# Operand parts interleaved in each head's 32 rows: six stack transfers of 256 KB in place of twenty-four of 64 KB, and a reordered set-up

**Profiler page.** The page is one execution under the profiler, slowest core; times in us unless marked ns, Lnnn a source line. Parts: engine busy times, 40 slices in busy tenths (PEclk is TensorE's granted clock), DMA queues, the critical chain, the costliest instruction groups (busy, mean ns, idle before and its releaser), DMA issues. The chain is left out here.

```text
span 1492.6 us, 31773 instructions
## 1 busy us (share of the span) xinstructions
PE 1262.9 (85%) x10601; PEld 841.2 (56%) x10601; DVE 1071.2 (72%) x2409; ACT 953.1 (64%) x1484; POOL 908.7 (61%) x1448
## 2 busy tenths in 40 slices
PE   2478989989989989998899998983399999999974
PEld 2244555655555555555555555542277777777643
DVE  4256877787797797697698698641566666667897
ACT  1035776666676676576677666551288887878776
POOL 2014656558867867767777867766404555565576
PEclk9558989989999898899899899785699999999998
DMA  3546563645545663544645544001355666664453
GB/s 56 68 63 79 93 96 92 81 100 88 107 100 93 114 88 101 95 90 106 97 104 100 105 79 80 22 18 43 113 192 201 214 240 222 225 234 152 128 155 106
DMA packets 114154, 169.44 MB, mean 114 GB/s; under 512 B 16101, under 2 KB 64151, under 8 KB 108874
## 3 DMA queue, kind: packets, MB, share of 16 engines
q1 hardware_dynamic: 103626, 149.43, 44.7%
q0 software_dynamic: 9088, 16.94, 4.1%
q10 hardware_dynamic: 1280, 1.05, 0.4%
HBM read 78.83 MB, written 38.97 MB: 79 GB/s over the span
## 5 line engine op out<-in xcount | busy, mean ns | idle before, releaser
L778 DVE TENSOR_REDUCE maxima<-pair 128x2 f32<-128x512 f32 (+1 forms) x768 | 492.9, 683 | 166.2 <-PE pair L971 163.6
L635 ACT ACTIVATE probs<-pair 128x1024 f32<-128x1024 f32 x384 | 392.5, 1022 | 128.8 <-PE pair L960 124.4
L503 POOL TENSOR_SCALAR_AFFINE_SELECT probs<-probs 128x512 f32<-128x512 f32 (+1 forms) x384 | 301.5, 792 | 270.7 <-ACT probs L635 267.4
L952 PE MATMUL pair<-k_stack,q_stack 24*128 24x256 f32 (+1 forms) x2048 | 234.0, 326 | 82.6 <-DVE maxima L778 33.5
L952 PEld LDWEIGHTS pair<-k_stack,q_stack 24*128 24x128 f32 x2048 | 161.1, 201 | 196.0 <-DVE maxima L778 114.4
L1365 POOL DMA_INDIRECT y_dram<-y_row,xin x156 | 154.0, 987 | 153.2 <-DVE y_row L1511 114.0
L960 PE MATMUL pair<-q_stack,k_stack 25*128 25x128 f32 (+1 forms) x2048 | 234.7, 330 | 3.9 <-ACT probs L635 3.9
L1546 DVE TENSOR_TENSOR h_lo<-h,h_hi 128x512 fp32r<-128x512 f32 x220 | 164.8, 753 | 86.2 <-ACT h_hi L1428 86.0
L1010 PE MATMUL pair<-probs,v_aug 128*32 128x512 f32 (+1 forms) x2048 | 217.7, 548 | 0.0
L971 PE MATMUL pair<-causal,ident_bf 128*128 128x256 bf16 (+1 forms) x768 | 192.6, 336 | 0.0
L960 PEld LDWEIGHTS pair<-q_stack,k_stack 25*128 25x128 f32 x2048 | 160.5, 205 | 8.1 <-ACT probs L635 4.3
(11 more groups left out here) (204 smaller groups left out, 2457.7 us busy)
## 6 DMA issues: line engine op xcount, KB each, us to landing
w_block<-w_dram SPq DMA_DIRECT2D x39, 1024.0 KB, 5.0
q_stack<-part_hi SPq DMA_DIRECT2D x256, 64.0 KB
k_stack<-part_hi SPq DMA_DIRECT2D x256, 64.0 KB
xin<-xs_dram SPq DMA_DIRECT2D x39, 260.0 KB, 4.6
q_stack<-part_lo SPq DMA_DIRECT2D x128, 64.0 KB
k_stack<-part_lo SPq DMA_DIRECT2D x128, 64.0 KB
w_block<-y_dram SPq DMA_DIRECT2D x16, 512.0 KB, 4.2
w_dram<-fw_hi SPq DMA_DIRECT2D x9, 512.0 KB, 3.2
```

What stands on the lines that cost most here:

```text
L503: nc.gpsimd.affine_select(out=v, in_=v, compare_op=ALU.is_ge, fill=0.0, base=0, pattern=[[0, v.shape[1]], [1, P]], channel_multiplier=-1). ...
L635: nc.scalar.activation(probs[s // 6][:, s % 6].rearrange("p b q -> p (b q)"), exp_pair[:].rearrange("p b q -> p (b q)"), ACT.Exp, scale=SC ...
L778: nc.vector.reduce_max(dst, src, AX.X).then_inc(max_done, 1)
L952: mm(max_bank[(c + b) % 3][:, a * w:(a + 1) * w], q[r, g, at:at + P], k[r, g, m * T:m * T + w], start=(a == 0), stop=False, skip_group_che ...
```

**Timings so far.**

| what | value |
|---|---|
| median of 3 runs | 1497.32 us (1493.37 to 1499.99) |
| profiled execution | 1494.36 us, span 1492.6 us |
| PE busy | 1262.9 us (85%) |
| DVE busy | 1071.2 us (72%) |
| ACT busy | 953.1 us (64%) |
| POOL busy | 908.7 us (61%) |
| data moved by DMA | 169.44 MB, mean 114 GB/s |

**Computes.**

```python
def _L0_attn_ref(x, q1_w, q2_w, k1_w, k2_w, v_w, c_w, lambda_q1, lambda_k1, lambda_q2, lambda_k2):
    ...
    q1 = heads(q1_w, hs); q2 = heads(q2_w, hs); k1 = heads(k1_w, hs); k2 = heads(k2_w, hs)
    v = heads(v_w, 2 * hs)
    att1 = jnp.einsum('bhqd,bhkd->bhqk', q1, k1) * scale
    att2 = jnp.einsum('bhqd,bhkd->bhqk', q2, k2) * scale
    att1 = jax.nn.softmax(jnp.where(causal, att1, neg), axis=-1)
    att2 = jax.nn.softmax(jnp.where(causal, att2, neg), axis=-1)
    lam1 = jnp.exp(jnp.sum(lambda_q1 * lambda_k1, axis=-1))
    lam2 = jnp.exp(jnp.sum(lambda_q2 * lambda_k2, axis=-1))
    lam = (lam1 - lam2 + LAMBDA_INIT)[None, :, None, None]
    att = att1 - lam * att2
    y = jnp.einsum('bhqk,bhkd->bhqd', att, v)
    ...
```

**Patch.** The parts of a head are interleaved: part r of channel d lies in row 4d + r of the head's 32 rows. So a part goes with one DMA of 256 KB from all 128 partitions of `part_hi` or `part_lo` to every fourth partition of a stack, 6 DMAs for a sequence in place of 24 of 64 KB, with the same bytes. Row 4d + 3 is filled once, with 0 in q and -1 in k, by eight DMAs of 256 KB on the scalar queue in place of four memsets of `k_stack` on GpSimd; row 31 takes the shift. The max matmuls read 31 rows in place of 24, the exp matmuls 32 in place of 25. In the set-up the four projection weights and the first input load first, VectorE splits them first, and TensorE waits for each group of weights only at its first use; the value weights are split after the first input, and the lambdas are computed inside step 0.

```diff
-    ROWS = 3 * HS
+    ROWS = 4 * HS - 1
...
-    STACK_IN = 16 * 3 * UNITS
+    STACK_IN = 16 * 3
...
             for i, name in enumerate(("q1_w", "q2_w", "k1_w", "k2_w")):
                 sp.dma_start(w_raw[:, i, :], t[name]).then_inc(weights_in, 16)
-            sp.dma_start(x_in[0][:], x_t[0]).then_inc(x_in_loaded[0], 16)
-            sp.dma_start(vw[:].rearrange("p h d -> p (h d)"), t["v_w"]).then_inc(weights_in, 16)
-            sp.dma_start(cw[:], t["c_w"].rearrange("(k p) n -> p k n", p=P)).then_inc(weights_in, 16)
+                if i == 1:
+                    sp.dma_start(x_in[0][:], x_t[0]).then_inc(x_in_loaded[0], 16)
+            sp.dma_start(vw[:].rearrange("p h d -> p (h d)"), t["v_w"]).then_inc(vw_in, 16)
+            sp.dma_start(x_in[1][:], x_t[1]).then_inc(x_in_loaded[1], 16)
+            sp.dma_start(cw[:], t["c_w"].rearrange("(k p) n -> p k n", p=P)).then_inc(cw_in, 16)
...
             def spread_high(n, j):
...
-                if j == 1 and n < 4:
-                    sp.wait_ge(stack_set, n + 1)
                 stack = (q_stack, k_stack)[j][n % 4]
                 for r in ((0, 2), (0, 1))[j]:
-                    for u in range(UNITS):
-                        at = 32 * u + HS * r
-                        sp.dma_start(stack[at:at + HS].bitcast(F32), part_hi[j][32 * u:32 * u + 32].bitcast(F32)
-                                     ).then_inc(stack_in[j][n % 4], 16)
+                    sp.dma_start(stack[r:P:4].bitcast(F32), part_hi[j][:].bitcast(F32)
+                                 ).then_inc(stack_in[j][n % 4], 16)
...
-                for u in range(UNITS):
-                    at = 32 * u + HS * r
-                    sp.dma_start(stack[at:at + HS].bitcast(F32), part_lo[j][32 * u:32 * u + 32].bitcast(F32)
-                                 ).then_inc(stack_in[j][n % 4], 16)
+                sp.dma_start(stack[r:P:4].bitcast(F32), part_lo[j][:].bitcast(F32)).then_inc(stack_in[j][n % 4], 16)
...
+            nc.gpsimd.memset(zero_rows, 0.0).then_inc(fills_ready, 1)
+            nc.gpsimd.memset(minus_rows, -1.0).then_inc(fills_ready, 1)
...
-            for i in range(4):
-                nc.gpsimd.memset(k_stack[i][:].bitcast(F32), -1.0).then_inc(stack_set, 1)
...
-            act.wait_ge(setup_dve, SETUP)
-            nc.scalar.activation(lam_sum[:], lam_sum[:], ACT.Exp).then_inc(lam_exp, 1)
+            act.wait_ge(fills_ready, 2)
+
+            def fill_stack(i):
+                act.dma_start(q_stack[i][3:P:4].bitcast(F32), zero_rows).then_inc(stack_set[i], 16)
+                act.dma_start(k_stack[i][3:P:4].bitcast(F32), minus_rows).then_inc(stack_set[i], 16)
...
             for n in range(2):
+                fill_stack(n)
+            for n in range(2):
                 high_x(n)
                 high_part(n, 0)
                 save_v(n)
                 high_part(n, 1)
             high_x(2)
+            for i in range(2, 4):
+                fill_stack(i)
...
-            link(nc.vector.memset(y_two[:], 0.0))
+            nc.vector.memset(y_two[:], 0.0)
             for i in range(4):
-                link(nc.vector.memset(v_aug[i][:], 0.0))
-                link(nc.vector.memset(v_aug[i][:, :, :, DV:DV + 1], 1.0))
-            dve.wait_ge(weights_in, 96)
+                nc.vector.memset(v_aug[i][:, :, :, DV:DV + 1], 1.0)
+                nc.vector.memset(v_aug[i][:, :, :, DV + 2:32], 0.0).then_inc(v_set, 1)
+            dve.wait_ge(weights_in, 64)
...
             for n in range(2):
                 low_x(n)
+                if n == 0:
+                    split_values()
                 low_part(n, 0)
...
-                    if s == 2 and i == 0:
+                    if s == 1 and i == 0:
+                        sum_lambdas()
+                    if s == 5 and i == 0:
+                        set_lambdas()
+                    if s == 8 and i == 0:
                         route.set_up_dve(dve)
...
-            pe.wait_ge(consts_ready, 2)
+            pe.wait_ge(consts_ready, 1)
```

More of the change, by code:

```diff
@@ L235, in attention @@
 def attention(nc, sb, sem, banks, ident, bias, route, t):
-    ROWS = 3 * HS
+    ROWS = 4 * HS - 1
     SLOTS = 12
-    SETUP = 25
+    LAMBDAS = 9
     TINY = 1e-18
-    STACK_IN = 16 * 3 * UNITS
+    STACK_IN = 16 * 3
     PER = RT // NQT
@@ L307, in attention @@
     weights_in = sem("weights_in")
+    vw_in = sem("vw_in")
+    cw_in = sem("cw_in")
     lam_loaded = sem("lam_loaded")
@@ L313, in attention @@
     consts_ready = sem("consts_ready")
-    stack_set = sem("stack_set")
+    fills_ready = sem("fills_ready")
+    stack_set = [sem(f"stack_set{i}") for i in range(4)]
+    v_set = sem("v_set")
+    w_ready = sem("w_ready")
+    vw_ready = sem("vw_ready")
     x_in_loaded = [sem(f"x_in_loaded{i}") for i in range(2)]
@@ L364, in attention @@
     fw_stored = sem("fw_stored")
+    zero_rows, minus_rows = probs[0][:, 0, 0, :], probs[1][:, 0, 0, :]
     rank_ps = m_bank[:, 0:(RT + 1) * E].rearrange("p (t e) -> p t e", e=E)
@@ L396, in _ @@
                 sp.dma_start(lam_in[:, i, :], row.broadcast_to([P, H * HS])).then_inc(lam_loaded, 16)
-            sp.dma_start(x_in[1][:], x_t[1]).then_inc(x_in_loaded[1], 16)
             def spread_high(n, j):
@@ L669, in _ @@
             high_x(2)
+            for i in range(2, 4):
+                fill_stack(i)
             for i in range(B + 4):
                 for s in range(SLOTS):
+                    if s == 0 and i == 1:
+                        for k in range(4):
+                            act.wait_ge(stack_set[k], 32)
                     if live(i - 1):
                         exponential(i - 1, s)
+                    if s == 3 and i == 0:
+                        act.wait_ge(setup_dve, LAMBDAS)
+                        nc.scalar.activation(lam_sum[:], lam_sum[:], ACT.Exp).then_inc(lam_exp, 1)
                     if s == 0 and live(i - 2):
@@ L720, in link @@
                 dve.wait_ge(setup_dve, chain[0])
-            link(nc.vector.memset(y_two[:], 0.0))
+            nc.vector.memset(y_two[:], 0.0)
             for i in range(4):
-                link(nc.vector.memset(v_aug[i][:], 0.0))
-                link(nc.vector.memset(v_aug[i][:, :, :, DV:DV + 1], 1.0))
-            dve.wait_ge(weights_in, 96)
-            for i in range(4):
[L728 to L750, removed]
-            for i in range(4):
-                nc.vector.tensor_copy(v_aug[i][:, :, :, DV + 1:DV + 2],
-                                      neg_lam[:].unsqueeze(1).unsqueeze(3).broadcast_to([P, NQT, H, 1])
-                                      ).then_inc(lam_set, 1)
+                nc.vector.memset(v_aug[i][:, :, :, DV:DV + 1], 1.0)
@@ new lines, in _ @@
+                nc.vector.memset(v_aug[i][:, :, :, DV + 2:32], 0.0).then_inc(v_set, 1)
+            dve.wait_ge(weights_in, 64)
+            ordered = lambda i: w_raw[:, i, :].rearrange("p (g u d) -> p u d g", g=QUADS, u=UNITS)
+            by = lambda a, i: a[:, i, :].rearrange("p (u d g) -> p u d g", u=UNITS, g=QUADS)
+            for i in range(4):
+                last = nc.vector.tensor_copy(by(w_hi, i), ordered(i))
+            link(last)
+            for i in range(4):
+                last = nc.vector.tensor_sub(by(w_lo, i), ordered(i), by(w_hi, i))
@@ new lines, in _, with split_values @@
+            last.then_inc(w_ready, 1)
+            def split_values():
+                flat = lambda a: a[:].rearrange("p h d -> p (h d)")
+                dve.wait_ge(vw_in, 16)
+                link(nc.vector.reduce_sum(vw_sum[:], vw[:], AX.X))
+                link(nc.vector.tensor_scalar(vw_sum[:], vw_sum[:], 1.0 / DV, None, ALU.mult))
+                link(nc.vector.tensor_sub(vw[:], vw[:], vw_sum[:].unsqueeze(2).broadcast_to([P, H, DV])))
+                link(nc.vector.tensor_copy(vw_hi[:], flat(vw)))
+                nc.vector.tensor_sub(vw_lo[:], flat(vw), vw_hi[:]).then_inc(vw_ready, 1)
@@ new lines, in sum_lambdas, with set_lambdas @@
+            def sum_lambdas():
+                dve.wait_ge(lam_loaded, 64)
+                for i in range(2):
+                    link(nc.vector.tensor_mul(lam_prod[:, i, :], lam_in[:, 2 * i, :], lam_in[:, 2 * i + 1, :]))
+                    link(nc.vector.reduce_sum(lam_sum[:, i, :],
+                                              lam_prod[:, i, :].rearrange("p (h d) -> p h d", d=HS), AX.X))
+            def set_lambdas():
+                dve.wait_ge(lam_exp, 1)
+                link(nc.vector.tensor_sub(neg_lam[:], lam_sum[:, 1, :], lam_sum[:, 0, :]))
+                link(nc.vector.tensor_scalar_add(neg_lam[:], neg_lam[:], -LAMBDA_INIT))
+                link(nc.vector.tensor_mul(tiny[:], neg_lam[:], neg_lam[:]))
+                link(nc.vector.tensor_scalar(tiny[:], tiny[:], TINY * TINY, None, ALU.is_lt))
+                link(nc.vector.scalar_tensor_tensor(out=neg_lam[:], in0=tiny[:], scalar=2.0 * TINY, in1=neg_lam[:],
+                                                    op0=ALU.mult, op1=ALU.add))
```

(14 more changed lines are left out.)

**After the run.** New time over old: 0.9433, so faster.

The kernel after takes 1410.4 us (median of 4 runs, 1408.85 to 1415.05) against 1495.46 us for the kernel before, timed again beside it (4 runs, 1493.37 to 1499.99). The ratio is 0.9433, with a 95% interval of 0.9399 to 0.9466: 85 us less. The forecast was 1435 us, in a range of 1395 to 1468.

What follows compares the result with a forecast made beforehand. The prediction took transfers to set the pace of the set-up and TensorE that of the steady attention. It summed 25 + 10 + 27 = 62 us of gain, so 1435 us, with a range of 1395 to 1468 us.

Steps and rivals of the forecast that it cites:

- About half of the engines are used, and 256 KB spread over all of them: Copies up to about 90 us: DMA share 0.58 read as half the engines, used by 8-partition writes; 256 KB transfers use all.
- 25 + 10 us at the start: Set-up and first two steps: first scores 25 us earlier, then about 10 of 14.36 idle us lost to copies saved.
- 27 us of the steady part: Steady attention: nearly all of TensorE's 27.5 us of waits for shift rows goes; the 30.1 us behind the maxima stay.
- The way to the other side: Stack copies: every-fourth-partition writes with eight fills slower, or shift rows held up longer; about 1500 us; chance of slower 0.05.

**Why the direction and most of the size were right, and what was missed.**

Three things recur below. The copies write the high and low parts of q and k into `q_stack` and `k_stack`. The shift rows are the negated row maxima, which are copied into `q_stack` before TensorE forms the scores a second time for the exponentials. The steady stretch is the time from the first exponential of ScalarE to the last.

**The main cause.** The kernel is 85 us faster chiefly because of where the copies write. Two kernels with 24 copies of 64 KB for each sequence, each copy into 8 partitions, show it. With every fourth of 32 partitions as destination the kernel takes 1420.22 us and its steady stretch 868.6 us; with 8 adjacent ones it takes 1483.85 us and the stretch 918.1 us. These 49.5 us are the addresses alone. The kernel with adjacent destinations is also 19.6 us later at the first exponential, but not by the addresses alone: it needs 32 fills of constant rows where the other has 8, and so issues its first copy at 18.68 and not at 10.05 us. The packets of the sync queue are as many in both (103626) and take 44.6% against 30.7% of 16 engines' span, that is 0.446 x 16 x 1487.3 us / 103626 = 102 ns and 0.307 x 16 x 1418.0 us / 103626 = 67 ns for one.

The Trainium skill has a rule that fits ("SBUF — State Buffer", section "Door 1: The DMA port swizzle"): a partition's DMA port follows from bits 2 to 4 and bit 6 of its number. By that rule 8 adjacent partitions of a head reach 2 ports, and every fourth of 32 reaches 8; the traces agree in direction, with 102 against 67 ns for a packet. With the page's 27.2 GB/s for each port, 2 ports would give an estimate of 54 GB/s. The kernel before moved 56 GB/s from 14 to 60 us, but 70 and 87 GB/s in the two windows from 60 to 90 us, so the figure is no ceiling for all of its traffic. The ports themselves show in no run here, and that they are the reason is not shown.

**"About half of the engines are used, and 256 KB spread over all of them": wrong as the reason.** The step took the low DMA share for the doing of small copies that write 8 partitions. Cut back to 8 partitions and 64 KB, with the spaced addresses, the copies keep the gain of the steady stretch whole (868.6 us, 869.1 with 6 copies of 256 KB). The size and number are worth 9.3 us at the start alone (first exponential at 60.6 us with 24 copies, at 51.3 with 6), which fits their being issued one by one: 5.86 + 2.79 = 8.65 us for the first 12 copies of one operand, against 1.28 + 0.61 = 1.89 us for 3 copies of 256 KB. The Trainium skill says how many engines take part in a copy ("DMA: Bandwidth & Descriptors", section "Why a DMA increments its semaphore by 16 and not by 1"): the largest number up to 16 that divides the slowest dimension of both sides. By it both kernels with 8 partitions for each copy use 8 engines, so that this number doesn't tell the fast one from the slow one; no run here shows the engines singly.

**That the forecast came near was in part luck.** The reason behind it was size and number, and the change that was made altered size, number and addresses at once. The prediction named the spaced addresses only as the danger, as its strongest case for no gain: that a write to every fourth partition is slower than one to 8 adjacent ones. Measured, it is the other way round, and the spaced addresses are most of the gain.

**25 + 10 us at the start: right, and a little small.** Forecast were 25 us to the first scores and 10 more in the first two steps; the first row maximum came 28.1 us earlier and the first exponential 39.3. With the new order of loads and preparations alone the first exponential came 8.0 us earlier (82.6 us in place of 90.6) and the kernel took 1489.4 us. From there to 24 copies with spaced addresses, together with the rows and fills that belong to them, it was 22.0 us more (60.6 us), and 6 copies in place of 24 gave the last 9.3. In the second of these steps no run parts the addresses from the fills.

**27 us of the steady part: the direction was right, the mechanism incomplete, the size too small.** Forecast was that the 27.5 us in which TensorE waited for shift rows would go, and the waits for the maxima stay. The first did go. But the waits for the maxima grew by 15 us, so TensorE's idle time hardly changed (71 us of the 780 from 100 to 880 us before, 69 after). The steady stretch still became 42.9 us shorter, because TensorE ran faster. I left its clock out of the sum, though the windows of the kernel before showed 0.91. There, each of the 8 waits of 2.5 to 4.2 us between 100 and 880 us was followed by some 10 us at a lower clock. One of them, 3.25 us long, ends at 135.18 us, in windows of the kernel before:

```profile
130.00:135.00 5.00, 1.93 (x21) 1.49 (x20) 3.02 (x5) 2.26 (x4) 2.15 (x3) 0.92 0.53 104
135.00:140.00 5.00, 4.27 (x36) 2.81 (x36) 3.41 (x6) 2.62 (x4) 1.92 (x6) 0.50 0.55 67
140.00:145.00 5.00, 5.00 (x40) 2.26 (x37) 1.42 (x3) 1.94 (x3) 4.04 (x12) 0.56 0.55 70
145.00:150.00 5.00, 4.53 (x52) 2.36 (x50) 3.79 (x9) 3.71 (x6) 2.75 (x3) 1.00 0.60 87
```

A granted clock of 0.50 is the lower of the two levels, 1.2 GHz. What the low clock costs can be estimated by adding 5 us x (1 - clock) over all windows of 5 us from 100 to 880 us with a clock under 0.95. It gives 68 us in the kernel before and 27 us in the kernel after: 41 us, nearly all of the 42.9. (By the mean time of a matmul, 95.1 and 90.3 ns, the 7458 matmuls of the kernel before would give 35 us.) The 41 us lie in one place: the 8 dips with a wait of 2.5 to 4.2 us cost 5.0 to 5.2 us each, 40.9 us in all, and the kernel after has no such wait. The other dips cost 27 us in both kernels.

Two pairs of kernels bear this out. With the shift rows sent three slots later and twice over, in place of later and once, TensorE waited 61.5 us longer for them (26 waits of 2.9 to 3.0 us from 100 to 880 us, where none had been over 1.3 us), and the same sum rose from 19 to 55 us: together 98 of the 102 us by which the kernel was slower. And between the two kernels with 24 copies it is 29 us with the spaced and 62 us with the adjacent destinations, 33 of the 49.5 us that the addresses cost. The Trainium skill describes such a loss ("TensorE: Matmul & The Clock Gate", section "HAM oscillation — how this bites in real kernels"), a kernel whose waits for DMA bring the low clock back again and again; the trace agrees for the waits of 2.5 to 4.2 us, with 0.50 behind them.

**What stays open.** Both kernels have dips of the clock with no wait of over 1.75 us in or ahead of them: 8 in the kernel before, beside one that goes on from the set-up, and 9 in the kernel after, at 27 us in each. What brings them isn't settled. That each long wait in the kernel before cost some 5.1 us of clock, and one of 2.9 us in the kernel with the doubled transfer mostly 1.7 us, isn't either.

**The way to the other side**, a write to every fourth partition that is slower than one to adjacent ones, was the opposite of what the runs showed. The 8 fills, 2 MB at the start, did no harm that shows: with them, TensorE's first transpose began at 4.23 us. Cut into 32 fills, as the adjacent destinations need, they did delay the start, as told above.

**What to carry to other kernels.**

When copies between partitions keep the DMA engines busy at a low rate, look at the partition numbers that one copy writes before its size: with the same 24 copies, writes to 8 spaced partitions made the steady stretch 49.5 us shorter than writes to 8 adjacent ones, while going to 6 large copies gave another 10 us. In this kernel, a wait of TensorE of 2.5 us or more cost more than its length, so look at the granted clock in short windows behind such waits. A wait that goes may come back in part on the next engine, here as 15 us behind the maxima, so a gain is best read from matmuls finished in a stretch and not from idle time.

**What the runs showed that I had not expected.**

- For 24 copies of 64 KB into 8 partitions each, the destination's partition spacing changed a packet's mean time from 102 to 67 ns and the share of the DMA engines from 100 to 880 us from 0.55 to 0.29, at 95 and 98 GB/s.
- The busy time of TensorE was the same before and after (708.89 and 711.40 of 780 us) while it finished 5.6% more matmuls.
- 25.6 us of added waits of up to 1.3 us each cost 12.4 us; 61.5 us more of waiting, in waits of 2.9 us, cost 102.0 us.
